# Routing tables of the first 64 images built inside the second attention round, the rest during the recurrence

## The chip, the cores and the metric

The kernel is one program on one NeuronCore of a Trainium2 chip. Its time is the device time of one execution in microseconds (us). A core has TensorE (PE in the profile; PEld is its weight load), VectorE (DVE), ScalarE (ACT), GpSimd (POOL) and SyncE (SP, which here issues all DMAs). Each engine works through its own list of instructions in order and waits on semaphores for the others.

## The reference

The input is 128 images of 3 x 64 x 64. A token is a 16 x 16 patch, so there are 16 tokens an image and 2,048 in all, each embedded to 128 numbers. Then:

```
h = patches @ w + b                                    # (128 images, 16 tokens, 128)
h = h + attention(layernorm(h))                        # 8 heads, two windows (9 and 17), inside an image
x = layernorm(h)
logits = x @ router_w + router_b                       # 8 experts, top 2, softmax of the two
y = sum over k, e of mask[k,e] * rw[k] * expert_e(mask[k,e] * x)
h = h + y
```

Each expert is an LSTM that scans over the 128 images as its time axis, with the 16 tokens of an image as batch:

```
gates = xt @ Wi + h @ Wh + b;  i, f, g, o = split(gates)
c = sigmoid(f) * c + sigmoid(i) * tanh(g);  h = sigmoid(o) * tanh(c);  out = h @ Wo + bo
```

It is run for both choices k and all 8 experts, 16 LSTMs with 16 rows each, whose input is zero where the token did not choose the expert. Step s needs only the input and the masks of image s. What an image's output needs beyond its own step are the routing weights of that image.

## The kernel before

**Attention.** The 2,048 tokens are four supers of 512 tokens (4 tiles of 128). A round (`attention(i, last)` on each engine) treats two supers as two interleaved streams z = 0, 1: round 0 has images 0 to 63, round 1 images 64 to 127. A round is: transpose of the embedding, layernorm, transpose back, q, k, v, 256 small score products a stream, softmax for two windows, 256 small head products a stream, output projection, layernorm, transpose, router product. `warm_up` products fill pauses of TensorE and their results aren't used. VectorE's layernorm has a chain of 15 small operations (`joint`), each of which waits for the one before. The round-1 lists also hold the split of the experts' weights in two fp16 parts: `weights_high` (L488, ScalarE, 8 experts) and `weights_low` (L617, VectorE, 8 experts), six of the first standing ahead of the copy of the transposed normed rows (`copy`, L462).

**Routing.** After round 1 VectorE picks both experts of all 16 tiles in a chain of operations on 128 x 128 (L794 to L815), ScalarE takes the exponential of the gap (L548), TensorE transposes the table `ck` (L361, 16 transposes), ScalarE copies each of four quarters twice (L552 masks, L553 weights), SyncE stores them to DRAM (L214) and loads masks and weights of an image pair back, spread to all partitions (L199, L203). TensorE multiplies the table with the output bias (L369), which VectorE adds to `h2` (L829), two supers ahead of the recurrence and two in its steps 1 and 2.

**Recurrence.** 128 steps, two groups g = 0, 1 of four experts. In a step TensorE has, in this order: turn of group 0's state (L407), products with the inputs of group 0 and with its state (L384, L397; 12 of each, 4 at a time side by side), most of group 1's input products, turn of group 1, one product of an earlier tile's output (L427, from step 9), the rest of group 1, and the first input product of group 0 of the step after. ScalarE takes tanh of the gates (L560) and of the cell (L565) and copies the turned state (L570). VectorE has products (L838), cell (L845), state (L855), the low part (L861), the weighted state (L871) and the masked input of step s + 2 (L882). GpSimd adds the two choices (L957). The recurrence begins with two masked inputs, all products of step 0 with inputs and with a zero state, then tanh.

## Time and profile before

| | us |
|---|---|
| median of 3 runs (lowest, highest) | 637.52 (631.94, 637.72) |
| the profiled execution, its own time | 636.42 |
| its span from the first to the last instruction | 634.3 |
| PE busy | 581.1 (92%) |
| DVE busy | 493.4 (78%) |
| ACT busy | 372.5 (59%) |
| POOL busy | 111.6 (18%) |
| chain that ended last | PE 86%, DVE 6%, issue 4%, ACT 2%, DMA 2% |
| mean granted TensorE clock, as a share of 2.4 GHz | 0.943 |

The span is one execution recorded by the profiler. A group's mean is over all instructions of that line and shape. The page's 40 slices show DMA only at the start (patches and weights) and as a thin, even load in the recurrence. Ends of TensorE's products are modelled, so short pauses can lie inside its busy time.

### The profile page before, as it was taken

To read this page: it belongs to the slowest core of one execution; us is meant where nothing else is said; L and a number is where in the kernel's file an instruction comes from. 1 tells how busy PE (TensorE), PEld (TensorE's weight loads), DVE (VectorE), ACT (ScalarE), POOL (GpSimd) and SP (SyncE) were. 2 spreads that over 40 slices of the span, in tenths; PEclk is the share of its full clock that TensorE was granted. 3 is DMA by queue.
4 is the path that set the end of the run, shared out by engine and by line. 5 is a ranking of instruction groups with operands and counts; after the bars stand their busy time and mean duration, and the time that the engine had idled before them with its cause. 6 is when DMAs were issued, how large, how long until landed. Compare 5 with 4: busy or idle time off the path is not lost.

```text
span 634.3 us, 19889 instructions
## 1 busy us (share of the span) xinstructions
PE 581.1 (92%) x7984; PEld 239.2 (38%) x7984; DVE 493.4 (78%) x1684; ACT 372.5 (59%) x1116; POOL 111.6 (18%) x288
## 2 busy tenths in 40 slices
PE   5967784687999999999999999999999999999997
PEld 2433543355233333333333333333333333333334
DVE  0576776877888888888888888888888888888885
ACT  1233753243666666666666666666666666666663
POOL 1380000000121121121121121121121121112111
PEclk9987777776999999999999999999999999999998
DMA  8950000003112212121222111221212221111210
GB/s 295 393 194 2 1 1 3 1 2 64 34 52 60 62 58 56 52 55 57 75 52 58 52 56 57 73 59 52 55 52 59 66 64 52 57 52 58 67 60 10
DMA packets 34251, 41.63 MB, mean 66 GB/s; under 512 B 7256, under 2 KB 19816, under 8 KB 34160
## 3 DMA queue, kind: packets, MB, share of 16 engines
q1 hardware_dynamic: 34160, 40.37, 20.9%
q8 instruction: 63, 1.03, 0.7%
q14 instruction: 28, 0.23, 0.1%
HBM read 39.12 MB, written 1.25 MB: 64 GB/s over the span
## 4 chain that ended last, share of the span: by engine, by line
PE 86%; DVE 6%; issue 4%; ACT 2%; DMA 2%; SPq 0%; DVEq 0%
PE quad L384 30%; PE quad L397 26%; PE quad L407 12%; PE quad L427 5%; PE quad L268 4%; PE quad L275 2%; PE quad L341 1%; PE quad L334 1%; PE quad L310 1%; ACT w L488 1%; DVE bn L679 1%; DMA work<-in_patches_dram 1%; PE quad L350 1%; PE quad L294 1%; PE quad L297 1%
## 5 line engine op out<-in xcount | busy, mean ns | idle before, releaser
L384 PE MATMUL quad<-w,xm 128*32 128x512 f16 x3072 | 257.4, 384 | 0.5 <-DVE xm L882 0.5
L560 ACT ACTIVATE work<-quad 128x384 f32<-128x384 f32 (+1 forms) x512 | 182.1, 382 | 52.4 <-PE quad L397 52.1
L397 PE MATMUL quad<-w,h 128*32 128x512 f16 x3072 | 212.3, 381 | 0.3
L957 POOL TENSOR_TENSOR mix<-hc 128x64 f32<-128x64 f32 x256 | 89.5, 350 | 464.2 <-DVE hc L871 451.8
L838 DVE SCALAR_TENSOR_TENSOR work<-work 128x256 f32<-128x256 f32 x256 | 109.4, 428 | 69.4 <-ACT work L560 69.2
L565 ACT ACTIVATE work<-work 128x128 f32<-128x128 f32 x256 | 79.9, 312 | 95.3 <-DVE work L845 95.3
L397 PEld LDWEIGHTS quad<-w,h 128*32 128x32 f16 x3072 | 57.9, 94 | 134.2 <-DVE h L861 76.9
L407 PE MATMUL quad<-cst,work 128*128 128x128 f32 x256 | 84.1, 328 | 5.7 <-DVE work L855 3.0
L384 PEld LDWEIGHTS quad<-w,xm 128*32 128x32 f16 x3072 | 69.6, 95 | 46.3 <-issue 1.6
L407 PEld LDWEIGHTS quad<-cst,work 128*128 128x128 f32 x256 | 35.5, 139 | 123.4 <-DVE work L855 122.3
L855 DVE SCALAR_TENSOR_TENSOR work<-work 128x128 f32<-128x128 f32 x256 | 74.8, 292 | 6.5 <-ACT work L565 1.1
L570 ACT ACTIVATE h<-quad 128x128 f16<-128x128 f32 x254 | 70.5, 278 | 14.7 <-PE quad L407 1.3
L845 DVE SCALAR_TENSOR_TENSOR work<-work 128x128 f32<-128x128 f32 x256 | 73.4, 287 | 4.4
L871 DVE TENSOR_TENSOR hc<-quad,work 128x128 f32<-128x128 f32 x256 | 72.4, 283 | 0.3 <-issue 0.3
L861 DVE TENSOR_TENSOR h<-quad,h 128x128 f16<-128x128 f32 x254 | 72.0, 283 | 0.7 <-ACT h L570 0.7
L882 DVE TENSOR_TENSOR xm<-xT,work 127x512 f16<-127x512 f16 x128 | 53.5, 418 | 0.7 <-DMA work<-scr_m 0.7
L427 PE MATMUL quad<-wo,mix 128*128 128x128 f32 x256 | 49.9, 285 | 0.0
L427 PEld LDWEIGHTS quad<-wo,mix 128*128 128x128 f32 x256 | 45.3, 222 | 0.0
L275 PE MATMUL quad<-tokw 128*128 128x512 f32 x48 | 26.1, 690 | 10.2 <-ACT work L515 10.2
L268 PE MATMUL quad<-work,tokw 128*128 128x512 f32 x24 | 14.0, 745 | 6.5 <-DMA work<-in_patches_dram 6.5
L679 DVE BATCH_NORM_STATS2 bn<-quad 128x6 f32<-128x128 f32 x16 | 3.5, 286 | 20.3 <-PE quad L252 20.3
L275 PEld LDWEIGHTS quad<-tokw 128*128 128x128 f32 x48 | 10.4, 231 | 21.1 <-issue 21.1
(137 smaller groups left out, 322.9 us busy)
## 6 DMA issues: line engine op xcount, KB each, us to landing
work<-scr_c SPq DMA_DIRECT2D x64, 256.0 KB, 3.3
work<-scr_m SPq DMA_DIRECT2D x64, 128.0 KB, 3.3
work<-in_patches_dram SPq DMA_DIRECT2D x4, 768.0 KB, 10.1
mix<-in_patches_dram SPq DMA_DIRECT2D x4, 768.0 KB, 11.3
w<-in_w_in_dram SPq DMA_DIRECT2D x1, 2048.0 KB, 13.2
mix<-in_w_in_dram SPq DMA_DIRECT2D x1, 2048.0 KB, 18.1
w<-in_w_hid_dram SPq DMA_DIRECT2D x1, 2048.0 KB, 18.7
out_dram<-h SPq DMA_DIRECT2D x16, 64.0 KB, 3.0
```

Source lines behind the costliest of these rows:

```text
L384: pe.matmul(gates(g, par)[32 * q:32 * q + 32], xm[:, par, part, 32 * e:32 * e + 32], w16[:, e, w, :], start=n == 0, stop=False)
L397: m = pe.matmul(gates(g, par)[32 * q:32 * q + 32], h16[:, 1 - par, part, 32 * e:32 * e + 32], w16[:, e, w, :], start=False, stop=n == 2)
L407: pe.transpose(turned[g][:, 0:P], h_row[:, g, :], ident).then_inc(pair["tr_ready"][g], 1)
L427: m = pe.matmul(y_bank[half], ring[:, e, half * P:(half + 1) * P], wo[:, e, :], start=e == 0, stop=e == EXPERTS - 1)
L560: act.activation(gt[:, g, gates], gate_bank[g][par][:, gates], ACT.Tanh, scale=unscaled).then_inc(pair[ready][g], 1)
L565: act.activation(thc[:, g, :], gt[:, g, 4 * P:5 * P], ACT.Tanh, scale=0.5).then_inc(pair["thc_ready"][g], 1)
L838: dve.scalar_tensor_tensor(out=prod[:, g, :].rearrange("p (a u) -> p a u", u=P), in0=gt[:, g, 0:2 * P].rearrange("p (a u) -> p a u", u=P), ...
L845: dve.scalar_tensor_tensor(out=gt[:, g, 4 * P:5 * P], in0=prod[:, g, P:], scalar=0.5, in1=prod[:, g, 0:P], op0=ALU.mult, op1=ALU.add).then ...
L855: dve.scalar_tensor_tensor(out=h_row[:, g, :], in0=gt[:, g, 3 * P:4 * P], scalar=1.0, in1=thc[:, g, :], op0=ALU.add, op1=ALU.mult).then_in ...
L861: dve.tensor_tensor(h16[:, s % 2, 1, cols(g)], turned[g][:, 0:P], h16[:, s % 2, 0, cols(g)], ALU.subtract).then_inc(pair["low_ready"][g], 1)
L871: dve.tensor_tensor(hc[:, cols(g)], turned[g][:, 0:P], cst_s[:, half, in_half * SEQ + g * HALF:in_half * SEQ + (g + 1) * HALF], ALU.mult). ...
L957: pool.tensor_tensor(ring[:, 4 * g:4 * g + 4, at:at + PATCHES], by_choice[:, :, 0, :], by_choice[:, :, 1, :], ALU.add).then_inc(pair["mixe ...
```

## The change

- `routing(i)` is a generator of VectorE operations for one round's 8 tiles (17 operations on at most 128 x 64). The first, for images 0 to 63, is drawn one operation at a time between the links of the first layernorm of round 1 and between the `weights_low` operations; the second, for images 64 to 127, is drawn one a step from steps 1 to 12 and 15 to 19 of the recurrence.
- In round 1 TensorE transposes the first two quarters of the table after the scores and makes their bias products; ScalarE copies them between the exponentials of the two streams, and copies the bias to SBUF, where GpSimd adds it to `h2`. GpSimd also clears the cell state (before: VectorE).
- The third and fourth quarters are transposed after steps 22 and 28 and copied by ScalarE at the ends of steps 23, 24, 29 and 30. Their bias is one more product an output tile (`output_bias`, 8 in all, from step 69 on). The stores follow in SyncE's list at steps 26 and 32.
- `weights_high` stands in the list as 3 before and 3 behind the copies of the normed rows, and 2 after the first exponentials. `weights_low` is spread over the round; none is left behind it (before: 4).
- The masked inputs 0 and 1 and the input products of step 0 stand ahead of the last router product. Step 0 has no products with the zero state.
- The tables move from `work` to the upper part of `mix`.

The diff, cut:

```
+TABLES = {2: 22, 3: 28}
+ROUTE_EXP = 13
+LATE_BIAS = 8
...
+        router_bank = [quads[1][:, 2 + z, 0:ROW_TILES * EXPERTS] for z in range(2)]
         y_bank = [quads[1][:, 2 + n, 0:P] for n in range(2)]
-        bias_bank = [quads[1][:, n, :] for n in range(NSUPER)]
+        bias_bank = [quads[0][:, 3, :], quads[0][:, 0, :]]
...
+        bias_sb = work[:, 0:2 * SUPER].rearrange("p (n c) -> p n c", n=2)
+        upper = mix[:, :, :].rearrange("p e n -> p (e n)")[:, sum(sizes.values()):]
+        ck = upper[:, 0:4 * P].rearrange("p (t n) -> p t n", t=TILES)
+        ckT_all = upper[:, 4 * P:20 * P]
+        ckT = ckT_all[0:2 * SEQ // PATCHES, :]
+        maskT = upper[0:2 * SEQ // PATCHES, 20 * P:28 * P].bitcast(F16)
+        mst = upper[:, 28 * P:32 * P].bitcast(F16).rearrange("p (h n) -> p h n", h=2)
+        cst_s = upper[:, 32 * P:32 * P + 4 * SEQ].rearrange("p (h n) -> p h n", h=2)
+        lg = upper[:, 40 * P:40 * P + 3 * TILES // ROUNDS * EXPERTS].rearrange("p (n t e) -> p n t e", n=3, e=EXPERTS)
...
+            sp.wait_ge(S["bias_cleared"], 1)
+            sp.dma_start(bo2[0:2 * EXPERTS, :], out_b).then_inc(S["w_out_in"], 16)
...
+                for ready, scr, src, stored in (("ckT_ready", scr_c, ckT[0:16, window], "c_stored"),
+                                                ("maskT_ready", scr_m, maskT[16:32, window], "m_stored")):
+                    sp.wait_ge(pair[ready][z], n // STREAMS + 1)
+                    sp.dma_start(scr[n * 32:(n + 1) * 32, :, :].rearrange("s k b -> k s b"),
+                                 src.rearrange("k (s b) -> k s b", b=PATCHES)).then_inc(pair[stored][z], 16)
             store_routing(0)
             store_routing(1)
-            sp.wait_ge(pair["scr_stored"][0], 32)
+            sp.wait_ge(pair["m_stored"][0], 16)
             for half in range(2):
                 load_masks(half, half)
+            sp.wait_ge(pair["c_stored"][0], 16)
             for half in range(2):
                 load_weights(half, half)
...
+                    if s in (TABLES[2] + 4, TABLES[3] + 4):
+                        store_routing(2 + (s == TABLES[3] + 4))
+                    if n < IMAGES // 2 and n % 16 == 0:
+                        z, stored = n // 16 % STREAMS, n // 16 // STREAMS + 1
+                        sp.wait_ge(pair["c_stored"][z], stored * 16)
+                        sp.wait_ge(pair["m_stored"][z], stored * 16)
...
+            def turn_routing(n, dst):
+                for t in range(ROW_TILES):
+                    m = pe.transpose(dst[:, t * P:(t + 1) * P], ck[:, n * ROW_TILES + t, :], ident)
+                m.then_inc(pair["ck_tr"][n % STREAMS], 1)
...
+                pe.wait_ge(pair["split_ready"][0], i + 1)
+                if last:
+                    pe.wait_ge(S["ck_ready"], 1)
+                    for n in range(2):
+                        turn_routing(n, quads[0][0:4 * EXPERTS, 1 + n, :])
+                    pe.wait_ge(S["w_out_in"], 32)
+                    pe.wait_ge(S["ones_ready"], 4 + 1)
+                    for n in range(2):
+                        pe.wait_ge(pair["ckT_ready"][n], 1)
+                        for t in range(n * ROW_TILES, (n + 1) * ROW_TILES):
+                            m = pe.matmul(bias_bank[n][:, t % ROW_TILES * P:(t % ROW_TILES + 1) * P],
+                                          ckT[0:2 * EXPERTS, t * P:(t + 1) * P], bo2[0:2 * EXPERTS, :],
+                                          start=True, stop=True)
+                        m.then_inc(S["bias_psum"], 1)
+                else:
...
+                if last:
+                    pe.wait_ge(S["high_ready"], EXPERTS)
+                    pe.wait_ge(S["w_low"], EXPERTS)
+                    pe.wait_ge(S["ones_ready"], 4 + 1)
+                    for g in range(2):
+                        from_inputs(g, 0, 0, alone=True)
...
+            def output_bias(t):
+                pe.wait_ge(S["y_ready"], t - 1)
+                pe.matmul(y_bank[t % 2], ckT_all[:, t * P:(t + 1) * P], bo2[:, :], start=True, stop=False)
...
+            from_inputs(0, 1, 1, (0,))
+            for g in range(2):
+                pe.wait_ge(pair["mixed"][g], 1)
+            for s in range(IMAGES):
...
+                if s % UNROLL == 5 and s // UNROLL >= LATE_BIAS:
+                    output_bias(s // UNROLL)
+                for n in (2, 3):
+                    if s == TABLES[n]:
+                        pe.wait_ge(S["ck_ready"], 2)
+                        pe.wait_ge(S["y_ready"], n - 1)
+                        turn_routing(n, quads[1][0:4 * EXPERTS, n, :])
...
+            def gap_exp(i):
+                tiles = slice(i * TILES // ROUNDS, (i + 1) * TILES // ROUNDS)
+                act.wait_ge(S["gap_ready"], i + 1)
+                act.activation(rt[:, 7, tiles], rt[:, 6, tiles], ACT.Exp).then_inc(S["gexp_ready"], 1)
+            def copy_weights(n, src):
+                act.wait_ge(S["ckT_cleared"], 1)
+                act.wait_ge(pair["ck_tr"][n % STREAMS], n // STREAMS + 1)
+                act.activation(ckT[:, n * SUPER:(n + 1) * SUPER], src, ACT.Copy
+                               ).then_inc(pair["ckT_ready"][n % STREAMS], 1)
+            def copy_masks(n, src):
+                act.activation(maskT[0:32, n * SUPER:(n + 1) * SUPER], src, ACT.Copy, scale=2.0
+                               ).then_inc(pair["maskT_ready"][n % STREAMS], 1)
...
-                    weights_high(0, 6)
+                    weights_high(0, 3)
+                    gap_exp(0)
                 for z in range(STREAMS):
                     copy(z, i, "xn_tr", B[z]["xnT"], 2, "xnT_ready")
+                if last:
+                    weights_high(3, 3)
...
+                        if last and w == 0 and z == 0:
+                            for n in range(2):
+                                copy_weights(n, quads[0][0:4 * EXPERTS, 1 + n, :])
+                                copy_masks(n, quads[0][0:4 * EXPERTS, 1 + n, :])
                     if w == 0 and not last:
                         embedding(0, i + 1)
+                    if w == 0 and last:
+                        weights_high(6, 2)
+                        for n in range(2):
+                            act.wait_ge(S["bias_psum"], n + 1)
+                            act.activation(bias_sb[:, n, :], bias_bank[n], ACT.Copy).then_inc(S["bias_copied"], 1)
...
+            act.wait_ge(S["bias_added"], 2)
...
+                if s == ROUTE_EXP:
+                    gap_exp(1)
+                for n in (2, 3):
+                    if s == TABLES[n] + 1:
+                        copy_weights(n, quads[1][0:4 * EXPERTS, n, :])
+                    if s == TABLES[n] + 2:
+                        copy_masks(n, quads[1][0:4 * EXPERTS, n, :])
...
+            def routing(i):
+                SCORE, REST, EQUAL = range(3)
+                tiles = slice(i * TILES // ROUNDS, (i + 1) * TILES // ROUNDS)
+                shape = [P, TILES // ROUNDS, EXPERTS]
+                rank = cst[:, C_RANK:C_RANK + EXPERTS].unsqueeze(1).to_broadcast(shape)
+                def cols(n):
+                    return rt[:, n, tiles].unsqueeze(2).to_broadcast(shape)
+                def choice(k, rows):
+                    return ck[:, tiles, rows:rows + 16].rearrange("p t (e k) -> p t e k", k=2)[:, :, :, k]
+                dve.wait_ge(S["dve_done"], (i + 1) * LINKS)
+                dve.wait_ge(S["diff_ready"], EXPERTS)
+                for n, src in enumerate((logits[:, tiles, :], lg[:, REST])):
+                    linked_done()
+                    link(dve.tensor_reduce(rt[:, n, tiles], src, AX_X, ALU.max))
+                    yield
+                    linked_done()
+                    link(dve.tensor_tensor(lg[:, EQUAL], src, cols(n), ALU.is_equal))
+                    yield
+                    linked_done()
+                    link(dve.tensor_tensor(lg[:, SCORE], lg[:, EQUAL], rank, ALU.mult))
+                    yield
+                    linked_done()
+                    link(dve.tensor_reduce(rt[:, 2, tiles], lg[:, SCORE], AX_X, ALU.max))
+                    yield
+                    linked_done()
+                    link(dve.tensor_tensor(choice(n, 16), lg[:, SCORE], cols(2), ALU.is_equal))
+                    yield
+                    if n == 0:
+                        linked_done()
+                        link(dve.scalar_tensor_tensor(out=lg[:, REST], in0=choice(0, 16), scalar=-BIG,
+                                                      in1=logits[:, tiles, :], op0=ALU.mult, op1=ALU.add))
+                        yield
+                dve.tensor_tensor(rt[:, 6, tiles], rt[:, 1, tiles], rt[:, 0, tiles], ALU.subtract
+                                  ).then_inc(S["gap_ready"], 1)
+                yield
+                dve.wait_ge(S["gexp_ready"], i + 1)
+                link(dve.tensor_scalar(rt[:, 3, tiles], rt[:, 7, tiles], 1.0, None, ALU.add))
+                yield
+                linked_done()
+                link(dve.reciprocal(rt[:, 4, tiles], rt[:, 3, tiles]))
+                yield
+                linked_done()
+                link(dve.tensor_tensor(rt[:, 5, tiles], rt[:, 7, tiles], rt[:, 4, tiles], ALU.mult))
+                yield
+                linked_done()
+                link(dve.scalar_tensor_tensor(out=choice(0, 0), in0=choice(0, 16), scalar=0.5, in1=cols(4),
+                                              op0=ALU.mult, op1=ALU.mult))
+                yield
+                dve.scalar_tensor_tensor(out=choice(1, 0), in0=choice(1, 16), scalar=0.5, in1=cols(5),
+                                         op0=ALU.mult, op1=ALU.mult).then_inc(S["ck_ready"], 1)
+                yield
+            first, second = routing(0), routing(1)
...
+                          beside=first if last else iter(()))
                 both(lambda z: tt(B[z]["h1"], B[z]["h1"], projb[:, :].unsqueeze(1).to_broadcast([P, ROW_TILES, P]),
                                   ALU.add))
                 if last:
-                    weights_low(0, 3)
+                    for e in range(4):
+                        weights_low(e, 1)
+                        next(first)
                 for z in range(STREAMS):
                     one(z, lambda z: dve.tensor_copy(B[z]["qT"], quads[z][:, 0, :]), "qkv_ready", ready="q_copied")
                     one(z, lambda z: dve.tensor_copy(B[z]["vt_f"], quads[z][:, 3, :]), ready="v_copied")
+                    if last:
+                        weights_low(4 + z, 1)
+                        next(first, None)
...
+                    weights_low(6, 1)
                 for z in range(STREAMS):
                     heads, own = head_parts(z)
+                    if last and z == 1:
+                        weights_low(7, 1)
...
+                if last:
+                    dve.wait_ge(S["ones_ready"], 4)
+                    masked_input(0)
+                    masked_input(1)
...
+                if 1 <= s < ROUTE_EXP or s >= ROUTE_EXP + 2:
+                    next(second, None)
...
+            pool.memset(bo2[:, :], 0.0).then_inc(S["bias_cleared"], 1)
...
+            pool.memset(ckT_all, 0.0).then_inc(S["ckT_cleared"], 1)
+            for n in range(2):
+                pool.wait_ge(S["bias_copied"], n + 1)
+                rows = h2[:, n * ROW_TILES:(n + 1) * ROW_TILES, :].rearrange("p t c -> p (t c)")
+                pool.tensor_tensor(rows, rows, bias_sb[:, n, :], ALU.add).then_inc(S["bias_added"], 1)
+            pool.wait_ge(S["bias_added"], 2)
+            pool.memset(gt[:, :, 4 * P:], 0.0).then_inc(S["zeroed"], 1)
...
```

## Rows read from the trace of the kernel before

**Rows 1.** Page, head line: span of the profiled execution.

```profile
span 634.3 us, 19889 instructions
```

**Rows 2.** Busy time, granted clock by stretch: us, per engine, PEclk, DMA share, GB/s.

```profile
90.00:95.00 5.00, 5.00 (x12) 2.92 (x13) 2.08 (x2) 0.26 (x1) 0.00 (x0) 0.50 0.00 0
...
140.00:145.00 5.00, 0.31 (x3) 0.22 (x2) 4.55 (x17) 0.21 (x1) 0.00 (x0) 0.54 0.00 0
...
155.00:157.00 2.00, 2.00 (x24) 0.90 (x20) 0.00 (x0) 0.00 (x0) 0.00 (x0) 0.50 1.07 224
```

**Rows 3.** Chain of waits in time order, second round: start, us, what.

```profile
83.06 6.23 ACT w L488 x6
...
89.83 2.07 PE quad L294 x2
```

**Rows 4.** Timeline, second round: start, us, engine, line, operation, idle before.

```profile
88.40 3.67 DVE L617 SCALAR_TENSOR_TENSOR w<-w,scl 128x1024 f16<-128x1024 f32 x3
...
101.99 0.69 DVE L655 TENSOR_TENSOR work<-work 128x512 f32<-128x512 f32 x1 [2.15 <-ACT work L465]
...
102.80 1.76 PE L310 MATMUL quad<-mix 32*32 32x64 f32 x106 [1.99 <-issue]
...
105.97 0.69 DVE L655 TENSOR_TENSOR mix<-mix 128x512 f32<-128x512 f32 x1 [1.11 <-ACT mix L465]
...
108.86 0.63 ACT L515 ACTIVATE mix<-mix 128x512 f32<-128x512 f32 x1 [2.48 <-DVE mix L655]
```

**Rows 5.** Timeline, first round: GpSimd beside VectorE.

```profile
26.12 11.54 POOL L936 TENSOR_TENSOR w<-w,mix 128x512 f32<-128x512 f32 x8 [23.05 <-DMA mix<-in_w_in_dram]
...
36.57 1.63 DVE L655 TENSOR_TENSOR work<-work,cst 128x512 f32<-128x512 f32 x1
```

**Rows 6.** Chain of waits, from the last normalisation to the masks.

```profile
136.92 1.04 DVE mix L660 x4
...
151.10 2.92 DMA work<-scr_m
```

**Rows 7.** Timeline, router product and first steps of the recurrence.

```profile
139.25 1.06 PE L350 MATMUL quad<-rw_sb,mix 128*128 128x8 f32 x8
...
158.00 0.42 DVE L838 SCALAR_TENSOR_TENSOR work<-work 128x256 f32<-128x256 f32 x1 [3.13 <-ACT work L560]
...
159.56 0.30 PE L407 MATMUL quad<-cst,work 128*128 128x128 f32 x1 [0.56 <-DVE work L855]
```

**Rows 8.** Chain of waits, two turns one step apart early in the recurrence.

```profile
167.30 0.33 PE quad L407
...
171.40 0.33 PE quad L407
```

**Rows 9.** Timeline, one steady step of the recurrence.

```profile
303.25 0.33 PE L407 MATMUL quad<-cst,work 128*128 128x128 f32 x1
...
303.95 0.82 PE L397 MATMUL quad<-w,h 128*32 128x512 f16 x12
...
306.23 0.28 DVE L871 TENSOR_TENSOR hc<-quad,work 128x128 f32<-128x128 f32 x1
...
306.49 0.29 DVE L855 SCALAR_TENSOR_TENSOR work<-work 128x128 f32<-128x128 f32 x1
...
306.91 0.33 PE L407 MATMUL quad<-cst,work 128*128 128x128 f32 x1
```

**Rows 10.** Groups by line: names, shapes, count, busy us, mean ns, idle before.

```profile
L427 PE MATMUL quad<-wo,mix 128*128 128x128 f32 x256 | 49.9, 285 | 0.0
...
L663 DVE SCALAR_TENSOR_TENSOR st<-st 128x8 f32<-128x8 f32 x28 | 4.7, 167 | 1.0
...
L361 PE MATMUL quad<-cst,work 128*32 128x128 f32 x16 | 3.6, 420 | 6.2 <-DVEq L817 6.2
...
L552 ACT ACTIVATE work<-quad 32x512 f16<-32x512 f32 x4 | 2.3, 580 | 2.7 <-PE quad L361 2.7
...
L798 DVE TENSOR_TENSOR work<-work,rt 128x128 f32<-128x128 f32 x2 | 0.6, 292 | 0.1
```

201 lines of the change are left out of this document (59 added, 142 removed).

## The prediction

> **What bounds the kernel now.** I read the page's chain that ended last first, then the windows by stage, then the timeline of the two stretches that the change touches, last one steady step. From 160 us on TensorE has work nearly all the time, and what happens there is set by 128 steps of about 3.66 us (303.25 to 306.91 [rows 9]). Before that the bound moves about. In the second attention round ScalarE holds the chain for 6.23 us with six weight conversions; the query products start only at 89.83, when the copy queued behind them is done [rows 3]. By then TensorE's clock is at 0.50, 1.2 GHz, through the whole stretch 90 to 95 [rows 2], after a pause of the engine. From 136.92 on nothing but the routing stands between the last layernorm and the recurrence: VectorE's chain of picks, transposes, copies, a store and a load of 2.92 us [rows 6], while TensorE is busy 0.31 of 5 us [rows 2]. The first turn of the recurrence is at 159.56 [rows 7]. So the gap that the change bears on runs from 137.96 (136.92 + 1.04) to 159.56, 21.6 us, and all of it is exposed.
>
> **Step 1, the gap.** Masks of images 0 to 63 will be there long before. Counting from 137.96: one masked input, about 0.4 us; 24 input products of step 0, two dozens of at most 0.82 us each at full clock [rows 9], less overlap 1.3; then 16 router products, two times 1.06 at most [rows 7], 2.0; the logits on VectorE, 0.3, which stand in its list ahead of the first product. From that product to the first turn the old trace has 159.56 - 158.00 = 1.56 us [rows 7], the same operations. Sum 5.7 us (rounded), against 21.6: **-15.9 us**. Step 0 loses its 24 products with a zero state; they lie in the 21.6. The last round's low parts of the inputs (two operations of 0.7 us) lie under the router products.
>
> **Step 2, the front of the second round.** Three conversions move behind the two copies, so copies wait for TensorE's transposes, not for ScalarE. The queries would start near 87.8 instead of 89.83. But VectorE takes over: its list is bound from here to its first attention operation, which was at 101.99 after an idle of 2.15 [rows 4]. New list: the old start of its weight parts, 88.40, later by what the routing adds to the layernorm chain; six weight parts of 3.67 / 3 = 1.22, 7.3; four copies of 0.7, 2.8; five routing operations, about 0.15 each with their waits, 0.8. The 12 operations between the layernorm's links: the form twice as long takes 0.292 and a link 0.167 [rows 10]; most of each fits in a link's wait. Bounds 0 and 12 x 0.292 = 3.5; I take 0.4, by the link, since both chains wait for themselves and not for each other. That gives 99.7, and some 0.2 of waits more: 99.9, **-2.1 us**. Stream 1 began at 105.97 because its scores ran late: they paused 1.99 us with nothing the profile names [rows 4]. They move ahead by about the same 2 us, as the v copy and the score products of stream 0 do. Ends: -3.1 (VectorE alone: 105.97 - 101.99 - its own 2.9 us of stream 0) and +1.4 (the 12 operations in full, 3.1 dearer).
>
> **Step 3, tables inside the softmax.** TensorE's 8 transposes (3.6 / 16 = 0.225 each, 1.8 us) and 8 bias products lie in its long idle stretch behind the scores and cost nothing; their cover is VectorE's softmax. ScalarE's four table copies of 0.58 [rows 10], 2.3 us, stand ahead of the exponential of stream 1, before which it idled 2.48 [rows 4]: cost 0, with 0.2 us to spare. If TensorE pauses again as it did in the scores, the exponential and VectorE behind it wait: up to +2.3. Two conversions and two bias copies, 3.3 us, lie in the next idle stretch before the second window's exponentials. Two weight parts stand where VectorE waits for the heads. DMA: four stores and four loads run in a stretch in which the queue has nothing else, cost 0.
>
> **Step 4, GpSimd beside VectorE.** GpSimd now adds two biases of 128 x 512 in the softmax, 1.44 us each (11.54 / 8). While it did such work in the first round, a VectorE operation with two SBUF inputs took 1.63 instead of 0.69 [rows 5, 4]. I take one such hit: **+0.9 us**; ends 0 and, both blocking in full, +2.9. The Trainium skill, "SBUF — State Buffer", section "Who interferes with whom", says that a VectorE instruction with two SBUF inputs and a GpSimd instruction that reads SBUF exclude each other for the whole instruction. The trace agrees in size (0.94 us longer, less than one GpSimd operation); by the rule taken at its worst the sum would be 2 us higher, which is the upper end I have from the rows.
>
> **Step 5, TensorE's clock.** The old first turn came after the clock had recovered (0.50 in 155 to 157 [rows 2]), so that price is inside the 21.6 us. In the new kernel TensorE works from 131 on and then pauses some 2 us while tanh, product and cell of step 0 run. The old clock was near half in 140 to 145 [rows 2]. A step at half clock has twice its product time, about 6.7 us instead of 3.66. Ends 0 and +3.4; I take **+2.0**, since the pause is short but the clock swung all through this round.
>
> **Step 6, inserts in the recurrence.** A steady step is a loop of latencies with little slack: the next turn at 306.91 follows VectorE's state operation of 306.49 [rows 9].
> - TensorE: 8 transposes of 0.225 in steps 22 and 28, 1.8 us, all of it on group 1's path. Ends 0.9 and 2.7.
> - ScalarE: four copies of 0.58 [rows 10] at the end of a step, where the next tanh follows with no idle time; less the overlap with the next operation 0.5 each, 2.0, and 0.1 for the exponential. Ends 0 and 2.4.
> - VectorE: 17 small operations between L871 (306.23) and L855 (306.49) [rows 9]. There is 0.07 us free behind an issue interval of 0.19; a 64-element operation needs about 0.14, so 0.07 us each, 1.2. Ends 0 and 17 x 0.29 = 4.9.
> - Late bias: 8 products of 49.9 / 256 = 0.2 [rows 10], 1.6. Ends 0 and 2.3.
> - Gone: two bias additions by VectorE in steps 1 and 2. The step between the turns of 167.30 and 171.40 took 4.10 [rows 8] against 3.66 [rows 9]; twice 0.44, -0.9.
>
> Together 1.8 + 2.1 + 1.2 + 1.6 - 0.9 = **+5.8 us**. SyncE's two late stores and waits lie in its slack of several us a step pair; cost 0. The end of the kernel is unchanged.
>
> **Sum.** -15.9 - 2.1 + 0.9 + 2.0 + 5.8 = -9.3 us. The profiled execution took 636.42 us (span 634.3 [rows 1]), which gives 627.1. It lies 1.1 us below the median of 637.52; the lowest run is 5.6 us below it. I say **627 us**.
>
> **Rivals.**
> - *The inserts are absorbed* and the clock holds. For it: two interleaved groups can lend each other slack, and TensorE's modelled busy time hides pauses. Against it: the additions in steps 1 and 2 did cost. Without most of the ScalarE and VectorE terms (3) and with the clock at 1.0 (2) it is 622. Chance 0.22.
> - *The second round gives it back.* The table copies wait for TensorE's transposes, and the exponential of stream 1 waits behind them (+2.3); both GpSimd additions block VectorE (+2.0 beyond mine); the routing costs its length in the layernorm (+1 to 3). The 1.99 us pause in rows 4 speaks for it, the idle 2.48 against. About 5 us together: 632, inside 1%. Chance 0.14.
> - *The gap only shifts.* The list order makes the recurrence wait for something that the sum takes as early: the bias sum on GpSimd, the weights' parts (the products of step 0 wait for all eight), the last logits. If the last of them came 8 us late, 635. All have 15 us or more of cover where the lists put them, or (logits) are counted. Chance 0.05.
> - *Slower: the steady step lengthens.* The two groups enter the loop with another phase, since step 0 is shorter, and settle where the turn of group 1 waits for VectorE every step. One mechanism, 127 steps: from 9.3 / 127 = 0.073 us a step on the gain is gone, and 0.13 gives 627 + 16.5 = 643.6, or near 644. For it: a loop of in-order engines can have more than one rhythm. Against it: after the step of 4.10 the old kernel came back to 3.66. Chance 0.04.
>
> **How the numbers follow.** The forecast itself has 0.55. Its own range takes the ends of the clock and the small terms: 623 to 631. To hold 8 in 10 over all cases the range is **620 to 634**: that takes in the absorbed case, the second round's, and leaves out the slow one and most of the shifted gap. About 1% (6.4 us) is what a measurement of this kernel can tell from no change, so faster means below 631.1: all of the forecast but a sliver, all of the absorbed case, a third of the second round's: 0.53 + 0.22 + 0.07, rounded 0.83. Slower 0.04, same the remaining 0.13.
>
> **What would show it.** The first turn (L407 before) near 142 to 145 us in the span. L294 of the second round before 88.5 and VectorE's first attention operation near 100. No idle of VectorE behind the first exponential beyond 1 us. A VectorE operation of over 1 us beside GpSimd's additions. The steps 22 and 28 near 4.5 us, 23, 24, 29, 30 near 4.1, the other steps 3.66 from step 1 on, those with a late bias 3.86. Wrong would be: a first turn behind 150, a steady step over 3.7, or a second round that ends later than 138.

## The result and the profile after

The changed kernel takes **629.5 us** (median of 18 runs, 624.5 to 631.6) against 637.5 us for the kernel before on the same chip (18 runs): a ratio of 0.988, with a 95% interval of 0.985 to 0.990. The forecast was 627, range 620 to 634, and the ledger below has the shape of its sum: a large gain in the gap, part of it given back. The sum gave back 6.6 of 15.9 us; the profiled execution gave back 7.2 of 13.5. What the sum did not have at all is 4.1 us ahead of the second round.

The profiled executions took 636.42 and 629.96 us. Page of the kernel after, its head and the shares of the chain that ended last:

```profile
span 628.0 us, 19846 instructions
...
PE 81%; DVE 12%; issue 4%; ACT 2%; DMA 1%; SPq 0%; DVEq 0%
```

The span is 6.3 us shorter than in [rows 1]. The DMA wait for the masks [rows 6] is no longer there. The front of the second round, timeline of the kernel after (start, us, engine, line, operation, idle before):

```profile
77.33 1.90 POOL L1034 MEMSET mix<- 128x2048 f32 x1
77.36 2.52 DVE L787 TENSOR_SCALAR mix<-mix,st 128x128 f32<-128x128 f32 x4
...
84.82 1.75 DVE L806 BATCH_NORM_STATS2 bn<-quad 128x6 f32<-128x128 f32 x8 [0.69 <-PE quad L265]
...
92.49 1.02 PE L328 MATMUL quad<-work,qkvw 128*128 128x512 f32 x2
...
103.59 0.69 DVE L782 TENSOR_TENSOR work<-work 128x512 f32<-128x512 f32 x1
...
106.37 0.69 DVE L782 TENSOR_TENSOR mix<-mix 128x512 f32<-128x512 f32 x1
...
109.26 0.63 ACT L557 ACTIVATE mix<-mix 128x512 f32<-128x512 f32 x1 [0.24 <-DVE mix L782]
...
113.64 0.92 DVE L782 TENSOR_TENSOR work<-work,st 128x512 f32<-128x512 f32 x1
114.48 1.75 DVE L782 TENSOR_TENSOR mix<-mix,cst 128x512 f32<-128x512 f32 x1
```

These answer to [rows 3, 4]. Read from the span's start everything is *later* than before: VectorE's first attention operation at 103.59 instead of 101.99. The batch-norm group of L806 tells why. Before, the same group stood here, in the kernel before's timeline:

```profile
80.69 1.75 DVE L679 BATCH_NORM_STATS2 bn<-quad 128x6 f32<-128x128 f32 x8 [0.69 <-PE quad L252]
```

So the round began 4.13 us late. Counted from that group the first attention operation comes at 18.77 instead of 21.30. The forecast's marks in absolute time were all missed by this (queries before 88.5, attention near 100, the end of the round by 138, first turn in 142 to 145). A second round that ends behind 138 was also one of its signs of being wrong; it ended at 139.81. With 4.13 taken off the marks stand at 88.36, 99.46, 135.68 and 143.81, each where it was expected. Gap and entry into the recurrence, after (they answer to [rows 6, 7]):

```profile
138.70 1.11 DVE L787 TENSOR_SCALAR mix<-mix,st 128x128 f32<-128x128 f32 x4
...
140.29 2.33 PE L312 MATMUL quad<-w,xm 128*32 128x512 f16 x24
142.55 1.88 PE L403 MATMUL quad<-rw_sb,work 128*128 128x8 f32 x8
144.28 1.85 PE L403 MATMUL quad<-rw_sb,mix 128*128 128x8 f32 x8
...
146.24 0.19 DVE L782 TENSOR_TENSOR logits<-quad,rb_sb 128x32 f32<-128x32 f32 x1 [1.51 <-PE quad L403]
...
147.94 0.45 PE L430 MATMUL quad<-cst,work 128*128 128x128 f32 x1 [1.26 <-DVE work L951]
```

The two dozens of router products take 1.88 and 1.85 us where [rows 7] have 1.06. The windows by stage (busy us per engine, then PEclk) say at which clock:

```profile
90.00:95.00 5.00, 4.85 (x23) 2.71 (x22) 5.00 (x14) 3.32 (x6) 0.00 (x0) 1.00 0.00 2
...
143.00:146.00 3.00, 3.00 (x15) 3.00 (x15) 0.19 (x1) 0.00 (x0) 0.00 (x0) 0.50 0.00 0
```

**The ledger of the two profiled spans** (us):

| stretch | before | after | difference | forecast |
|---|---|---|---|---|
| start to the batch-norm group of the second round | 80.69 | 84.82 | +4.1 | 0 |
| to the end of the last normalisation | 57.27 | 54.99 | -2.3 | -1.2 |
| to the first turn (gap) | 21.60 | 8.13 | -13.5 | -15.9 |
| first step, longer by the clock | 3.63 | 4.98 | +1.35 | +2.0 |
| the other steps, to the last turn | | | +4.0 | +5.8 |

Sum -6.3. One execution stands on each side, and the old kernel's own stretches vary: in the profile of a control below, which has the old code from the second round on, the second and the third take 54.29 and 26.16 us instead of 57.27 and 21.60 (TensorE's granted clock was 0.50 from 135 to 160 us there). The -2.3 is inside that scatter; of the gap 13.5 to 18.0 us are gone, whichever of the two is the measure.

A step is read from one turn of group 0 (L430) to the next. Timeline of steps 22 and 23 of the kernel after, with the four transposes (L293) and one table copy (L523):

```profile
230.13 0.33 PE L430 MATMUL quad<-cst,work 128*128 128x128 f32 x1
...
232.50 0.60 PE L293 MATMUL quad<-cst,mix 128*32 128x128 f32 x4
...
234.22 0.33 PE L430 MATMUL quad<-cst,work 128*128 128x128 f32 x1
...
235.73 0.57 ACT L523 ACTIVATE mix<-quad 32x512 f32<-32x512 f32 x1
236.21 0.62 ACT L601 ACTIVATE work<-quad 128x384 f32<-128x384 f32 x2
...
238.26 0.33 PE L430 MATMUL quad<-cst,work 128*128 128x128 f32 x1
```

4.09 and 4.04 us instead of 3.66. VectorE's inserts (the routing operations) are another matter. Two turns of group 1, from step 2 to step 3, with a routing operation (L710) between them:

```profile
158.56 0.33 PE L430 MATMUL quad<-cst,work 128*128 128x128 f32 x1
159.55 0.28 DVE L967 TENSOR_TENSOR hc<-quad,mix 128x128 f32<-128x128 f32 x1
159.74 0.22 DVE L710 TENSOR_TENSOR mix<-logits,rt 128x64 f32<-128x64 f32 x1
159.88 0.28 DVE L951 SCALAR_TENSOR_TENSOR work<-work 128x128 f32<-128x128 f32 x1
...
162.22 0.33 PE L430 MATMUL quad<-cst,work 128*128 128x128 f32 x1
```

3.66 us from turn to turn, the steady step: the insert costs nothing.

### The profile page after: what moved, and what is told of

Read it like the earlier page. It is cut to its first block, busy times and chain, and to the rows that moved or that the text cites. A ratio compares the mean times of both kernels' runs of the same rounds, so it can differ in the third digit from the quotient of the medians.

```text
span 628.0 us, 19846 instructions
## 1 busy us (share of the span) xinstructions
PE 582.6 (93%) x7960; PEld 241.2 (38%) x7960; DVE 489.8 (78%) x1694; ACT 372.5 (59%) x1119; POOL 117.9 (19%) x293
## 4 chain that ended last, share of the span: by engine, by line
PE 81%; DVE 12%; issue 4%; ACT 2%; DMA 1%; SPq 0%; DVEq 0%
PE quad L312 30%; PE quad L420 26%; PE quad L430 12%; PE quad L446 5%; PE quad L281 2%; DVE mix L782 2%; DVE work L782 1%; PE quad L388 1%; PE quad L381 1%; PE quad L403 1%; DVE mix L787 1%; DVE bn L806 1%; DVE work L934 1%; DMA work<-in_patches_dram 1%; ACT work L601 1%
## 5 line engine op out<-in xcount | busy, mean ns | idle before, releaser
L430 PE MATMUL quad<-cst,work 128*128 128x128 f32 x256 | 84.3, 329 | 5.7 <-DVE work L951 3.1
L430 PEld LDWEIGHTS quad<-cst,work 128*128 128x128 f32 x256 | 35.6, 139 | 123.6 <-DVE work L951 120.4
L967 DVE TENSOR_TENSOR hc<-quad,mix 128x128 f32<-128x128 f32 x256 | 72.3, 282 | 0.4 <-issue 0.3
L677 DVE TENSOR_TENSOR xm<-xT,mix 127x512 f16<-127x512 f16 x128 | 53.5, 418 | 0.0
L806 DVE BATCH_NORM_STATS2 bn<-quad 128x6 f32<-128x128 f32 x16 | 3.5, 286 | 20.6 <-PE quad L265 20.6
```

The costliest lines, as they stand in the source:

```text
L430: pe.transpose(turned[g][:, 0:P], h_row[:, g, :], ident).then_inc(pair["tr_ready"][g], 1)
L967: dve.tensor_tensor(hc[:, cols(g)], turned[g][:, 0:P], cst_s[:, half, in_half * SEQ + g * HALF:in_half * SEQ + (g + 1) * HALF], ALU.mult). ...
```

## The experiments

**Theory 1:** each term is what the lists make it, and what was lost lies in three places that can be removed: GpSimd's new memset and bias additions beside VectorE, the router products ahead of the first turn, the list ahead of the attention. **Theory 2:** such terms don't add up; the work waits elsewhere, or TensorE's clock decides. The kernel after once more, with a profile of its own:

> The changed kernel once more, unaltered. Theory 1 (the 4.1 us by which its second round began late are 1.4 us of GpSimd's memset of the table, which is in every execution, and about 2.7 us that belong to one execution: VectorE's four normalising operations of stream 1 in the first round took 2.17 instead of 1.11 us because GpSimd's first subtraction met them): the second batch-norm group of the second round starts near 82 to 83 us when the first collision is absent, near 84.8 when it is there; the memset costs 1.4 us in both. Theory 2 (the new list itself delays the first round): it starts near 84.8 again, with the four operations at 2.2 us. The first turn of the recurrence comes about 8.1 us after the last normalisation in both.

627.15 us, ratio 0.985 (0.977 to 0.994). The same losses at other sizes: batch-norm group at 85.38, gap 8.33, first step 6.15. Its timeline in the first round:

```profile
25.61 3.20 DVE L787 TENSOR_SCALAR mix<-mix,st 128x128 f32<-128x128 f32 x4
26.19 4.95 POOL L1018 TENSOR_TENSOR w<-w,mix 128x512 f32<-128x512 f32 x3 [22.96 <-DMA mix<-in_w_in_dram]
```

GpSimd's first subtraction starts while VectorE is still normalising stream 1: 3.20 us for what took 1.11 before, when the group started at 25.18, GpSimd at 26.12, and the group was as good as over. In the ledger's execution it was 2.17 (starts 25.40 and 26.15). TensorE waits for that group, so this meeting costs 1.1 to 2.1 us by itself. More follows. Windows of the kernel before and of the kernel after:

```profile
28.00:32.00 4.00, 4.00 (x23) 2.80 (x22) 1.38 (x2) 1.26 (x2) 4.00 (x4) 1.00 1.05 397
...
28.00:32.00 4.00, 4.00 (x12) 2.00 (x11) 0.77 (x2) 0.60 (x1) 4.00 (x3) 0.57 1.06 399
```

After the wait TensorE ran at a granted clock of 0.57 (0.58 in this execution), and the first two pairs of records behind it (L328 and L329, 128x512) took 1.68 and 1.91 us instead of 1.02 each. The nine profiled kernels of this document without the meeting all have 1.00 in this window. The first round's score products start at 35.76 instead of 32.79. Two kernels below have the memset but not this meeting, "Router products inside the recurrence" and "The kernel after with the old order". Their batch-norm groups stand at 81.79 and 82.82, near the 82 to 83 that the expectation gave for that case.

**GpSimd moved.** The memset goes behind the bias rows in GpSimd's order, ahead of its wait for the scale; the bias additions wait for the last heads:

```
+            pool.memset(ckT_all, 0.0).then_inc(S["ckT_cleared"], 1)
             pool.wait_ge(S["sum_ready"], EXPERTS)
...
-            pool.memset(ckT_all, 0.0).then_inc(S["ckT_cleared"], 1)
...
+            pool.wait_ge(pair["half_ready"][1], ROUNDS)
             for n in range(2):
                 pool.wait_ge(S["bias_copied"], n + 1)
```

> GpSimd's memset of the table moves ahead of its wait for the sums (into the first softmax), and its two bias additions wait until ScalarE's last head copy of the second round. Theory 1 (GpSimd costs VectorE time on the path in both places, 1.4 us at the memset and 1.3 us at the additions): VectorE's four normalising operations beside the old memset take 1.11 instead of 2.52 us, the operations at the additions 0.69 instead of 0.92 and 1.75, and the time falls by about 2.7 us against the changed kernel. Theory 2 (this time is slack that ScalarE or TensorE would take anyway): the operations get shorter but the first turn of the recurrence, counted from the second round's batch-norm group, comes no more than 0.3 us sooner. Theory 3 (the exclusion holds for any pair of instructions): VectorE loses the same time at the new places.

**621.44 us**, 0.977 (0.969 to 0.985). Timeline of this kernel:

```profile
74.17 1.14 DVE L787 TENSOR_SCALAR mix<-mix,st 128x128 f32<-128x128 f32 x4
...
124.79 2.50 POOL L1039 TENSOR_TENSOR h<-h,work 128x512 f32<-128x512 f32 x2 [50.11 <-ACT mix L489]
...
136.42 1.06 PE L403 MATMUL quad<-rw_sb,work 128*128 128x8 f32 x8
137.34 1.04 PE L403 MATMUL quad<-rw_sb,mix 128*128 128x8 f32 x8
...
140.18 0.45 PE L430 MATMUL quad<-cst,work 128*128 128x128 f32 x1 [1.48 <-DVE work L951]
```

Beside the memset the four normalisations took 2.52; without it 1.14. Those 1.4 us are the edit's own. From the batch-norm group (80.25) to the end of the last normalisation it is 54.28 instead of 54.99, but the next kernel keeps both bias additions beside VectorE and has 54.34. So moving the additions gave nothing that these traces show. The rest came along: no collision in the first round in this execution, and the window 135 to 140 ran at a granted clock of 0.99, so the router products took 1.06 and 1.04 and the gap 5.65 us. **That is the forecast's 5.7, with the same list of products.** The kernel after's 8.13 is the clock's work. The first step behind it took 5.03, as long as the kernel after's, at a granted clock of 0.50 in 140 to 143. All four runs (620.5 to 622.6) lie below all of the kernel after, here and above. So what came along is more than one execution's luck; why the edit brings it is open.

**Router products inside the recurrence.** The second round's router products stand one a step in steps 1 to 8, with the logits at the end of step 8, instead of all ahead of the first turn; the routing of the last images starts at step 10, its tables in steps 38 and 44.

```
+                if 1 <= s <= 8:
+                    z, at = (s - 1) // 4, (s - 1) % 4
...
+                    m = pe.matmul(router_bank[z][:, at * EXPERTS:(at + 1) * EXPERTS],
+                                  B[z]["xnT"][:, at * P:(at + 1) * P], rw_sb[:, :], start=True, stop=True)
```

> The last router products (16) go from ahead of the recurrence into its steps 1 to 8, two... one a step and tile, 8 in all for both streams, with their additions on VectorE at the end of step 8; the second routing starts at step 10, its tables at steps 38 and 44. Theory 1 (what is left between the last normalisation and the first turn, 8.1 us, is the router product at half clock and the logits that wait for it ahead of the first product): the first turn comes 4 us sooner after the last normalisation, near 4.2 us, and steps 1 to 8 stay at 3.66 us because TensorE has no output product there: time down by 3.5 to 4 us. Theory 2 (the gates' tanh and the first masked inputs bound it): the first turn comes less than 1.5 us sooner. Theory 3 (any product in a step is paid): 8 x 0.12 to 0.2 us come back in steps 1 to 8.

622.43 us, 0.980 (0.972 to 0.989). Timeline of this kernel:

```profile
139.03 0.43 DVE L945 SCALAR_TENSOR_TENSOR work<-work 128x256 f32<-128x256 f32 x1
...
140.59 0.30 PE L430 MATMUL quad<-cst,work 128*128 128x128 f32 x1 [0.89 <-DVE work L962]
```

The gap is 4.46, the first step 3.63, steps 1 to 7 stay at 3.66, step 8, which has the logits too, takes 3.94. One small product a step is free; sixteen records of such products in a row ahead of the turn were 3.7 us at half clock. The recurrence from the second turn on is 0.65 us longer than in the kernel after (467.20 for 466.55). The clock did not hold all through: the 28 records of input products ahead of the turn took 2.89 us, and 1.70 in the kernel with all three edits, whose first step then took 4.98. The price moves between the two places. Gap and first step together are 13.1 and 14.5 us in the two executions of the kernel after, 10.7 with GpSimd moved, and 8.1 to 9.2 in the four kernels with the router in the loop.

**The kernel before with the new order of conversions alone** (Step 2 by itself):

```
-                    weights_high(0, 6)
+                    weights_high(0, 3)
                 for z in range(STREAMS):
                     copy(z, i, "xn_tr", B[z]["xnT"], 2, "xnT_ready")
+                if last:
+                    weights_high(3, 3)
```

> The kernel before with one part of the change alone: of the six weight conversions in front of the normed rows' copies, three stand behind them. Theory 1 (ScalarE's order bounded the front of the second round, and the change's gain in that round is this part): the query products start about 2 us sooner and at full clock, the first attention operation of VectorE 3 to 4 us sooner, counted from the round's batch-norm group (21.3 us before), and the whole kernel is 3 to 4 us faster. Theory 2 (the pause of TensorE inside the scores, 1.99 us with no releaser, holds the second stream): stream 0 gains, stream 1 starts less than 1 us sooner, the kernel gains under 1 us.

631.02 us (10 runs), 0.994 (0.990 to 0.998). Timeline of this kernel:

```profile
85.08 1.02 PE L294 MATMUL quad<-work,qkvw 128*128 128x512 f32 x2
...
94.13 0.69 DVE L657 TENSOR_TENSOR work<-work 128x512 f32<-128x512 f32 x1 [1.94 <-ACT work L465]
95.06 1.76 PE L310 MATMUL quad<-mix 32*32 32x64 f32 x106 [2.10 <-issue]
...
98.23 0.69 DVE L657 TENSOR_TENSOR mix<-mix 128x512 f32<-128x512 f32 x1 [1.23 <-ACT mix L465]
```

Counted from the batch-norm group the attention starts 5.3 us earlier (15.98 instead of 21.30), at least one of them by the clock: these two query products take 1.02 us, those of [rows 3] 2.07. Against the control's execution, with the old order as well, it is 3.7 us earlier (19.71). The runs give the order, with the clock that it keeps up, 5.0 us in the old kernel by the medians and 4.0 by the ratio (1.5 to 6.5).

**The kernel after with the old order** (all six conversions ahead of the copies) is the other half:

```
-                    weights_high(0, 3)
+                    weights_high(0, 6)
                     gap_exp(0)
...
-                if last:
-                    weights_high(3, 3)
```

> The changed kernel with all six weight conversions in front of the normed rows' copies, as before the change. Theory 1 (in the new list VectorE bounds the front of the second round, with six low parts and the routing, so ScalarE's order is worth less than the 5.3 us that it gave the kernel before): the first attention operation of VectorE comes 1 to 3 us later than in the changed kernel (18.8 us after the batch-norm group), the time rises by 1 to 3 us. Theory 2 (the order part is the whole gain of the round and adds up): it comes 5 us later and the time rises by 5 us, to 632.

629.17 us, 0.985 (0.978 to 0.991): no slower than the kernel after. Timeline:

```profile
85.10 6.34 ACT L512 ACTIVATE w<-w,scl 128x1024 f16<-128x1024 f32 x6
...
92.07 1.25 PE L328 MATMUL quad<-work,qkvw 128*128 128x512 f32 x2 [1.41 <-ACT work L486]
...
102.89 0.69 DVE L780 TENSOR_TENSOR work<-work 128x512 f32<-128x512 f32 x1 [0.91 <-ACT work L489]
```

From the batch-norm group the attention starts at 20.07 instead of 18.77. Under the new list VectorE bounds this front, so the order of ScalarE's work is worth 1.3 us there, and 3.7 to 5.3 in the old kernel. At the end of the last normalisation it is 2.4 us (57.41 for 54.99). The span is no longer than the kernel after's all the same, because this execution had no collision in the first round and began the second 2.0 us earlier (82.82). The medians can't tell the two kernels apart.

**All three**: GpSimd moved, router in the loop, and the output products wait for the mask copies of the tables only ahead of output tiles 5 and 6 (steps 49 and 57):

```
-                    for z in range(STREAMS):
-                        pe.wait_ge(pair["maskT_ready"][z], 1 + (t > 2 + z))
+                    if t in (5, 6):
+                        pe.wait_ge(pair["maskT_ready"][t - 5], 2)
```

> Both edits that gained (GpSimd's table memset and bias additions moved, the last router products inside the recurrence), and of the waits on the mask copies ahead of an output's first product only the two that are needed (steps 49 and 57). If the gains are independent (2.7 to 4 us each against the changed kernel, read from their own stretches), the time is 618 us or a little below and the first turn stands near 138 us in the span, 4.3 us after the last normalisation. If the clock's phase made one of them look larger, it is 620 to 622. Steps 33, 41 and 65 fall from 3.75 to 3.67 if a few waits ahead of one product cost 0.08 us; they stay if the product's own start costs it.

620.78 us, 0.972 (0.967 to 0.978). Gap 4.19; steps 33, 41 and 65, which took 3.74 to 3.75 in the kernel after, take 3.66. So do steps 49 and 57, where one of the two waits is left: two waits ahead of a product cost 0.08 us, one cost nothing. Whether the gains add is not settled. Against the kernel after on the same chip (627.15) the two edits alone brought 5.7 and 4.7 us, and together, in another set of runs, the time is above the 618 that the expectation gave for gains that add. The ratios say otherwise: 0.985, 0.977 and 0.980 would add to 0.972, which is what was measured (0.967 to 0.978). In the profiled executions the two gains overlap. Taking the router products out made the gap 3.7 us shorter in the kernel after (4.46 for 8.13), but only 1.5 us beside the other edit (4.19 for 5.65), whose gap already had the full clock.

**Parts late**: all three, with the low weight part 5 behind the heads.

```
-                        weights_low(4 + z, 1)
+                        if z == 0:
+                            weights_low(4, 1)
...
+                        weights_low(5, 1)
```

> all_three with one low part (1.24 us on VectorE) taken from the front of the second round to the place behind the head products, where VectorE idled 1.6 us. Theory 1 (VectorE's list bounds the round's front): both streams' first attention operations come 1.2 us sooner, the idle time behind the heads shrinks to 0.3 us, and the last normalisation ends 1.2 us sooner. Theory 2 (TensorE's pause inside the scores, about 2 us without a releaser, bounds stream 1): stream 0 starts 1.2 us sooner, stream 1 less than 0.4, and the end of the round does not move by more than 0.5 us.

619.73 us, 0.971 (0.964 to 0.979). Timeline:

```profile
98.96 0.69 DVE L792 TENSOR_TENSOR work<-work 128x512 f32<-128x512 f32 x1 [0.31 <-ACT work L499]
99.83 1.69 PE L344 MATMUL quad<-mix 32*32 32x64 f32 x106 [0.71 <-issue]
...
102.92 0.69 DVE L792 TENSOR_TENSOR mix<-mix 128x512 f32<-128x512 f32 x1 [1.10 <-ACT mix L499]
```

Stream 0 starts 0.8 us earlier against all three (17.97 for 18.77), stream 1 by 0.08 only, and the round ends no earlier (54.42 for 54.22): Theory 2 holds here. From this point stream 1 waits for ScalarE behind TensorE's scores.

**All with a guard**: all three, and GpSimd waits for the first normalisation of stream 1, the later one, before its subtractions. The same line in the kernel before, alone, is the control.

```
             pool.wait_ge(S["w_in_in"], 32)
+            pool.wait_ge(pair["xn_ready"][1], 2)
```

> all_three, with GpSimd's eight subtractions of the first round held until VectorE has normalised stream 1. Theory 1 (VectorE's normalising operations lose 1.1 to 2.1 us, and TensorE then its clock, in those executions in which GpSimd's first subtraction starts before they are all issued): the four operations take 1.11 us in the profile, the highest of its times stays under 621 us where all_three had 623.2, and the lowest stays near 618. Theory 2 (the scatter of the times is the clock's phase alone): the same scatter, 618 to 624. GpSimd starts at most 0.5 us later and nothing waits for that.

> The kernel before with the same one wait on GpSimd. Theory 1: the times at 640 us and over go, the median falls by 0 to 2 us, the lowest stays near 632. Theory 2: 632 to 641 as without it.

**All with a guard takes 619.83 us** (618.7 to 620.5), 0.974 (0.972 to 0.977), the control 634.55, 0.997 (0.995 to 0.999). Timeline of the first:

```profile
25.12 1.11 DVE L797 TENSOR_SCALAR mix<-mix,st 128x128 f32<-128x128 f32 x4
26.38 5.87 POOL L1040 TENSOR_TENSOR w<-w,mix 128x512 f32<-128x512 f32 x4 [23.16 <-DVE mix L797]
```

The collision can't happen here, and the four runs lie within 1.8 us, where those of all three span 5.0. That the guard did this is not shown: the profiled execution of all three had no collision either (1.11 us, GpSimd's start at 27.19), and four runs are few. The control's 0.3% is small but clear of no change. The best version is this one or parts late, some 16 to 18 us below the kernel before. What scatters with the time is the clock: the kernel after's 18 runs have a mean granted clock of 0.951 to 0.953 up to 626.9 us and of 0.946 to 0.949 from 629.2 on. Window of the control's profiled execution:

```profile
135.00:140.00 5.00, 4.65 (x22) 4.06 (x20) 2.35 (x8) 2.34 (x4) 0.00 (x0) 0.50 0.00 0
```

There TensorE was at 1.2 GHz in the stretch in which the kernel "GpSimd moved" had 0.99. The old gap, 26.16 us in this execution, shows the clock too: the 32 bias records took 7.19 us instead of 4.08, and the recurrence's products waited behind them.

## Why the prediction was right, and where its sizes were off

**Step 1, the gap.** The mechanism held. The size, -15.9, came out as -13.5, because the list ran at half clock: the 16 router records took 3.73 us instead of the 2.1 of [rows 7], and the 24 input records 2.33 instead of 1.48 in "GpSimd moved", together 2.5 us. Step 5 had put the clock's price behind the first turn only. Steps 1 and 5 together were -13.9 and are -12.1. The list itself was sized right, 5.65 us where the clock was full; the step's terms add to 5.56, not 5.7.

**Step 2, the front.** -2.1 forecast, -2.5 measured for stream 0, and -3.7 for stream 1, whose score products began 1.9 us earlier and paused 0.16 us instead of 1.99. These sizes rest on one old execution; from the control's (19.71 and 22.72) they would be -0.9 and -1.2. The reason (VectorE takes over from ScalarE) is shown by the pair of order experiments and by VectorE having no idle time ahead of 103.59. The two ends given for this step don't follow from its terms: they come to -3.2 and +1.0. The 12 routing operations between the layernorm's links cost 0.75 us, not 0.4: the chain took 3.42 us instead of 2.67.

**Step 3, tables in the softmax.** Forecast 0. The exponential of stream 1 had 0.24 us of idle left (109.26), the forecast's 0.2, and no wait appeared.

**Step 4, GpSimd.** One hit of 0.9 was forecast; two VectorE operations lost 0.23 and 1.06, together 1.3 us. The Trainium skill's rule ("SBUF — State Buffer", "Who interferes with whom"), that a VectorE instruction with two SBUF inputs and GpSimd's reads exclude each other, agrees with the pair at 113.64 and 114.48, neither of which lost more than one GpSimd operation takes. The round ended no earlier where the two were kept apart (54.28 against 54.34), so whether the 1.3 us were on the path is not shown.

**The step that was missing: +4.1 us ahead of the second round.** The sum has no term for the diff's memset of 128 x 2048 on GpSimd; Step 4 prices the two bias additions alone. It lay beside VectorE's normalising group and took 1.4 us from it. The same section of the Trainium skill says that `tensor_scalar` can enter a mode in which it takes the port pair shared with GpSimd for the whole instruction, and it keeps the exception for a GpSimd that only writes to the form with two SBUF inputs; 2.52 against 1.14 us agrees, though no run shows which mode the group was in. The other 2.7 us began with the collision at 25.40 in the first round, where the change edits nothing: 0.2 is the later start, 1.1 the collision's own, and the rest TensorE's clock behind it (0.57). That the change causes the collision is not shown, and the traces speak against it. What decides is the distance between two starts, VectorE's group and GpSimd's first subtraction, which waits for a DMA: 0.75 and 0.58 us where they met, 0.94 and more where they did not. "The kernel after with the old order" has its group at 25.41 and GpSimd at 26.51, and no collision. Of the eight profiled kernels with the new list two have it, and their groups start at 24.55 to 25.61, those with the old list at 24.45 to 25.82.

**Step 6, the inserts.** Forecast +5.8, measured +4.0. The two steps with transposes (22 and 28) take 4.09, not 4.5: four transposes are 0.60 us, not 0.9, and lie partly beside other work, so 0.9 us instead of 1.8. The four with copies take 4.03 to 4.08, 1.6 us instead of 2.1. VectorE's inserts gave 0 in steps 1 to 9, 11, 12, 15 and 17 to 19, and 0.12 and 0.22 in steps 10 and 16, instead of 1.2. Step 16 has the addition of an output in VectorE's list as well; in the kernel with the router in the loop step 24 has both too and takes 3.92 (3.71 before). Why step 10 costs is open. The late bias gave 8 x 0.22 = 1.8 for 1.6, the bias additions gone -0.9 as forecast. Not in the sum: +0.08 in each of six steps (25, 33, ... 65), 0.5 in all. Those are the two mask waits ahead of an output product: they went where both, or one of them, were taken away.

**The rivals.** "The inserts are absorbed" was right for VectorE alone. "The second round gives it back" was wrong in place: that give-back came before the round. "The gap only shifts" did not happen, since no input of step 0 was late. The steady step is 3.66, so the slower rival fell. **The errors sum** to +4.1 (start) - 1.1 (second round) + 2.4 (gap) - 0.65 (first step) - 1.8 (inserts) = +2.95, and the profiled execution stands 2.9 above the 627.1 of the sum. That the total was near is thus partly luck, errors of opposite sign. Two more slips move no term: from 3.66 to 6.7 us is 3.0, not the 3.4 of Step 5, and a third of the second rival's 0.14 is 0.05, so the chance of "faster" sums to 0.80, not 0.83.

## What to carry to other kernels

When a step leaves a chain of waits, what takes its place is a list of instructions, and its length at full clock can be forecast well from rows (5.7 against 5.65 here); add the same list at half clock as its upper end. Profile the old kernel more than once: one execution of it gave a baseline of 21.6 us for the gap, another 26.2. In a loop bound by latency, price an insert by where it stands: in VectorE's issue slack it was free, but for 0.2 us in a step that has an output's addition too; on TensorE ahead of a turn it cost most or all of its length (0.43 us for four transposes of 0.60). Give every new operation of GpSimd, a memset too, a place where VectorE has nothing that others wait for, and hold it there with a semaphore.

## What the runs showed of the hardware

- TensorE was granted half clock while it worked without a pause: 3.00 of 3.00 us busy in 143 to 146, at 0.50. In 140 to 143 it had been busy 3.00 of 3.00 us as well, at 0.63 (ends of products are modelled). Why the same list runs at 0.99 in one kernel and at 0.50 in another stays open. The scatter of the times goes with the mean clock; that it comes from it is not shown.
- A short wait of TensorE has a price behind it. In the first round 1.13 and 2.17 us of idle time (the collision) were followed by a granted clock of 0.57 and 0.58 in 28 to 32 us, against 1.00 in nine traces without that wait, and the q, k and v products took 6.9 and 6.6 us instead of 5.2.
- A single GpSimd subtraction of 128 x 512 that starts 0.6 to 0.8 us into a run of four VectorE normalisations stretched it from 1.11 to 2.17 and to 3.20 us.
- TensorE pauses inside the second round's 256 score products of 32 x 64 with nothing in the profile that explains it: 1.99, 0.16, 2.10 and 0.71 us in the kernels before, after, with the new order alone and with the parts late. In all eleven traces the pause stands behind the same product, the 150th, and the rest begin 3.2 to 3.8 us after the first. So it looks longer where stream 1's products are ready sooner. The first round has one behind the 147th (2.8 to 3.3 us). The cause is open.
